# Window attention over 64 tokens, rebuilt to take all 12 heads of a 128-token tile in one turn

## The edit

- One turn is now a tile of 128 tokens with all 12 heads: scores, softmax and probabilities are 128 x 768. There are 32 turns instead of 64 units, and 40 turns with the fill are written out without a loop.
- The scores of a tile are 12 matmuls of 32 rows (two heads) by 64 columns of the array, each streaming 128 columns, into three banks. Keys are placed by 12 DMAs a part. There is one set of score banks, not two.
- x arrives already split into high and low float32r and packed to 128 rows: the patch stage and the router make it (three planes of 128 rows, so those scratch tensors hold twice the bytes), VectorE's split in the attention falls away. Three buffers of x instead of two.
- Queries and keys together are 3 blocks of 128 outputs with 5 float32r matmuls of 256 columns each (15 a part, 24 before); values are 2 blocks of 5 float32r matmuls of 192 columns (10 a part, before 16 float32 matmuls of 96 columns).
- The router's input product goes from 2 float32 matmuls of 512 columns to 5 float32r ones.
- The fold of the norm's shifts into the biases moves from the end of the MLP stage to the end of the patch stage; the gains are folded and split in the MLP stage.
- "cos" keeps its algorithm in a function of its own.

```diff
...
+NT = TOKENS // P
+XRING = 3
+PAIRS = HH // 2
...
-def split_layer(pe, out, lhs, rhs):
-    pairs = [(a[m], b[n]) for a, b in zip(lhs, rhs) for m, n in ((0, 0), (0, 1), (1, 0))]
...
+def packed_rows(pe, out, x, cols, high, low, outs):
+    pairs = ((x[:, 0, cols], high[:, 0, outs]), (x[:, 0, cols], low[:, 0, outs]), (x[:, 2, cols], high[:, 1, outs]),
+             (x[:, 2, cols], low[:, 1, outs]), (x[:, 1, cols], high[:, 0, outs]))
     for n, (a, b) in enumerate(pairs):
         last = pe.matmul(out, a, b, start=(n == 0), stop=(n == len(pairs) - 1))
     return last
...
+                sp.wait_ge(y_stored, 64)
+                for j in range(XRING):
+                    sp.dma_start(w["part_xs"][:, j, :, :].bitcast(F32), y_dram[j]).then_inc(w["tok_x_loaded"][j], 16)
+                sp.wait_ge(rows_placed, 32)
...
+                def fold_columns():
+                    for which in ("tok", "ffn"):
+                        pe.wait_ge(w["done"][which], w["counts"][which])
+                    pe.wait_ge(evacuated, TILES * GROUPS)
+                    jobs = [(R_IN_COL, "r_in", "r_ln", 0, P), *((QK_COL + c, "ffn_qkv", "ln1", c * P, P) for c in range(3)),
+                            *((FC1_COL + k, "fc1", "ln2", k * P, P) for k in range(KM)),
+                            *((V_COL + c, "ffn_qkv", "ln1", 2 * DIM + c * HALF, HALF) for c in range(2))]
+                    for at, name, norm, c0, rows in jobs:
+                        last = layer(pe, ps_patch[0][0:rows, at:at + 1],
+                                     [w[name + "_raw"][0:feature_rows(c), c, c0:c0 + rows] for c in range(2)],
+                                     [w[norm + "_b"][0:feature_rows(c), c:c + 1] for c in range(2)])
+                    last.then_inc(cols_mm, 1)
...
-                            act.activation(yT[:, c, :], ps_h[c][0:HALF, :], ACT.Identity,
-                                           bias=w["ff2_col"][:, c:c + 1]).then_inc(y_ready, 1)
+                            rows, at = (slice(0, P), 0) if c == 0 else (slice(REST, P), 2)
+                            act.activation(yT[rows, at, :], ps_h[c][rows, :], ACT.Identity,
+                                           bias=w["ff2_col"][rows, c:c + 1]).then_inc(y_high, 1)
...
+                    if active(1):
+                        for c in range(2):
+                            wait(dve, y_high, 2 * (i - 1) + c + 1)
+                            if c == 0:
+                                dve.scalar_tensor_tensor(yT[:, 1, :], ps_h[0][:, :], w["ff2_col"][:, 0:1], yT[:, 0, :].bitcast(F32),
+                                                         ALU.add, ALU.subtract).then_inc(y_ready, 1)
+                            else:
+                                dve.scalar_tensor_tensor(yT[0:REST, 2, :], ps_h[1][REST:P, :], w["ff2_col"][REST:P, 1:2],
+                                                         yT[REST:P, 2, :].bitcast(F32), ALU.add, ALU.subtract).then_inc(y_ready, 1)
...
+def window_phase(nc, w, kind, x_dram, res_dram, out_dram, first_group):
+    high, low = w[f"{kind}_qkv_high"], w[f"{kind}_qkv_low"]
+    proj_w = w[f"{kind}_proj"]
+    qk_bias = w["tok_qk_b"] if kind == "tok" else w["ffn_shift"][:, QK_COL:QK_COL + 3]
     row = ROW if kind == "ffn" else DIM
-    score_scale = 1.0 if cos else float(HD) ** -0.5
-    Q0, K0, V0 = 0, DIM, 2 * DIM
+    score_scale = float(HD) ** -0.5
+    L_S, L_SUM, L_T, L_PV, L_OUT, L_V = 3, 4, 5, 6, 7, 3
+    TURNS = NT + L_OUT + 1
+    KEYS = ((0, HALF, 0, 0), (0, HALF, 1, 1), *((1 if n else 0, 32 * n, 2, n - 1 if n else 2) for n in range(4)))
+    KLOADS = 2 * len(KEYS)
...
+        kmask = mem.sb("kmask", [HALF, 2, 2, 2, PART])
+        vblk = mem.sb("vblk", [P, 2, 2, 2, HH, 2 * HD])
+        rowmax = mem.sb("rowmax", [P, PAIRS, 4])
+        shifted = mem.sb("shifted", [P, 2, PAIRS, 4, SEQ])
+        probs = mem.sb("probs", [P, 3, PAIRS, 4, SEQ])
+        total = mem.sb("total", [P, HEADS])
+        rtotal = mem.sb("rtotal", [P, 2, HEADS])
+        probsT = mem.sb("probsT", [P, 2, 2, PAIRS, P])
...
+        ps_s = mem.ps("ps_s", (P, PAIRS, 512))
+        ps_t = [mem.ps(f"ps_t{c}") for c in range(2)]
+        ps_x = mem.ps("ps_x")
+        ps_o = mem.ps("ps_o")
+        ps_r = mem.ps("ps_r")
...
+                def load_keys(j, entries):
+                    for c, row0, chunk, b in entries:
+                        for hh in range(2):
+                            rows = slice(32 * b + HD * hh, 32 * b + HD * (hh + 1))
+                            source = slice(row0 + HD * hh, row0 + HD * (hh + 1))
+                            sp.dma_start(kmask[rows, j % 2, c, hh, :], qk[source, j % 2, chunk, :]).then_inc(kmask_loaded[j % 2], 16)
...
+            @block.tensor
+            def _(pe):
+                def scores(n):
+                    j, t = divmod(n, 2)
+                    if t == 0:
+                        wait(pe, kmask_loaded[j % 2], 16 * KLOADS * (j // 2 + 1))
+                        wait(pe, qk01_ready, 2 * (j + 1))
+                    wait(pe, shift_done, n)
+                    for c in range(2):
+                        for a in range(2):
+                            cols = slice(t * P + a * SEQ, t * P + (a + 1) * SEQ)
+                            for b in range(PAIRS):
+                                rows = span(b, 2 * HD)
+                                last = pe.matmul(ps_s[span(a, SEQ), b, span(c, P)], qk[rows, j % 2, c, cols],
+                                                 kmask[rows, j % 2, c, :, cols], start=True, stop=True)
+                    last.then_inc(scored, 1)
...
+                def project_qk01(j):
+                    wait(pe, x_loaded[j % XRING], 16 * (j // XRING + 1))
+                    wait(pe, qk01_ready, 2 * j)
+                    wait(pe, v_top, 2 * (j - 1))
+                    wait(pe, v_bottom, 2 * (j - 1))
+                    for c in range(2):
+                        last = packed_layer(pe, ps_x[:, span(c, PART)], high, low, x[:, j % XRING, :, :], span(c, P))
+                    last.then_inc(qk01_mm, 1)
+                def project_qk2(i, j):
+                    wait(pe, o_ready, min(i - L_PV + 1, NT))
+                    wait(pe, qk2_ready, j)
+                    packed_layer(pe, ps_o[:, PART:2 * PART], high, low, x[:, j % XRING, :, :], span(2, P)).then_inc(qk2_mm, 1)
+                def project_values(i, j):
+                    wait(pe, qk01_ready, 2 * min((i + 1) // 2, PARTS))
+                    for t in range(2):
+                        last = packed_rows(pe, ps_x[:, span(t, DIM)], x[:, j % XRING, :, :], span(t, P), high, low,
+                                           slice(2 * DIM, 3 * DIM))
+                    last.then_inc(v_mm, 1)
...
+                for i in range(TURNS):
+                    if tile(i, L_S) is not None:
+                        scores(tile(i, L_S))
+                    if tile(i, L_PV) is not None:
+                        mix(i, tile(i, L_PV))
+                    if part_of(i, 0) is not None:
+                        project_qk01(part_of(i, 0))
+                    if part_of(i, L_V) is not None:
+                        project_values(i, part_of(i, L_V))
+                    if tile(i, L_T) is not None:
+                        transposes(tile(i, L_T))
+                    if part_of(i, 1) is not None:
+                        project_qk2(i, part_of(i, 1))
+                    if tile(i, L_PV) is not None:
+                        project(tile(i, L_PV))
...
+            @block.vector
+            def _(dve):
+                dve.memset(oT[HALF:HALF + 1, :, 1, :], 1.0).then_inc(ones_set, 1)
+                for i in range(TURNS):
+                    n = tile(i, L_OUT)
+                    if n is not None:
+                        j, t = divmod(n, 2)
+                        wait(dve, projected, n + 1)
+                        wait(dve, res_loaded[j % 2], 16 * (j // 2 + 1))
+                        wait(dve, stored[j % 2], 16 * (j // 2))
+                        if kind == "tok":
+                            dve.tensor_tensor(outb[:, j % 2, t, :], ps_r[:, 0:DIM], res[:, j % 2, t, :], ALU.add).then_inc(out_ready, 1)
+                        else:
+                            dve.scalar_tensor_tensor(outb[:, j % 2, t, :], ps_r[:, 0:DIM], res[:, j % 2, t, DIM:DIM + 1],
+                                                     res[:, j % 2, t, 0:DIM], ALU.mult, ALU.add).then_inc(out_ready, 1)
+                    n = tile(i, L_S)
+                    if n is not None:
+                        rows = ps_s[:, :, 0:2 * P].rearrange("p b (h k) -> p b h k", k=SEQ)
+                        wait(dve, scored, n + 1)
+                        dve.tensor_reduce(rowmax[:, :, :], rows, AX, ALU.max).then_inc(maxed, 1)
+                        wait(dve, maxed, n + 1)
+                        wait(dve, exped, n - 1)
+                        dve.tensor_tensor(shifted[:, n % 2, :, :, :], rows, rowmax[:, :, :].unsqueeze(3).to_broadcast([P, PAIRS, 4, SEQ]),
```

(171 more changed lines are left out.)

556 lines of the change are left out of this document (253 added, 303 removed).

## The computation

```python
# 64 images x 64 tokens, D = 192, 12 heads of 16, all float32
x = layernorm(patches @ patch_w + patch_b) + pe       # identity
y = gelu(x @ ff1_w + ff1_b) @ ff2_w + ff2_b
qkv = y @ qkv_w + qkv_b
scores = einsum('bwqhd,bwkhd->bwhqk', q, k) * dh ** -0.5
x = softmax(scores) @ v @ proj_w + proj_b + x         # "tok"
x = gelu(x @ ff1_w + ff1_b) @ ff2_w + ff2_b + x
x = cosine_attention(x)                               # "cos", untouched
# routed block
e = gelu(ln(x, r_ln) @ r_in_w.T + r_in_b)             # router, gives bits
xa = ln(x, ln1); q, k, v = xa @ wq.T + bq, xa @ wk.T + bk, xa @ wv.T + bv
s = softmax(einsum('bhqd,bhkd->bhqk', q, k) / 4)
h = x + bits[:, :, 0:1] * (s @ v @ wo.T + bo)         # "ffn"
# ... MLP with fc1, fc2, and a low-rank adapter
```

## Where the time went without the edit

| | |
|---|---|
| median time of 3 runs | 1319.36 us (1319.25 to 1322.31) |
| the profiled execution, its own time | 1315.64 us |
| its span | 1313.2 us |
| its mean granted TensorE clock | 0.969 |
| TensorE busy (matmul) | 1235.2 us, 94% |
| TensorE weight load busy | 944.7 us, 72% |
| VectorE busy | 784.6 us, 60% |
| ScalarE busy | 558.8 us, 43% |
| GpSimd busy | 323.0 us, 25% |

### One profiled run, no edit

One profiled execution on the slowest core, in us unless ns is written; L12 is line 12 of the kernel. 1 busy time (PEld: TensorE's weight loads), 2 busy tenths in 40 slices (PEclk: granted clock), 3 DMA queues, 4 the chain that ended last, 5 costly groups with the idle time before them and its releaser, 6 DMA issues. The chain is left out here.

```text
span 1313.2 us, 29313 instructions
## 1 busy us (share of the span) xinstructions
PE 1235.2 (94%) x9952; PEld 944.7 (72%) x9952; DVE 784.6 (60%) x2065; ACT 558.8 (43%) x1089; POOL 323.0 (25%) x455
## 2 busy tenths in 40 slices
PE   6999997899999899996999997997999998999998
PEld 6999996566666699873555555654666665898997
DVE  3322321788888354444989986665888885455442
ACT  0332332344444444433666665652544443423232
POOL 2221220222222111113444443112222222101001
PEclk8999999999999899997999998998999999999999
DMA  9533211122222111101111112542122222213221
GB/s 245 177 103 114 73 48 36 37 62 61 66 58 56 49 49 48 48 25 32 33 34 36 36 25 78 166 146 50 45 66 67 57 64 56 74 50 86 61 73 39
DMA packets 109104, 89.53 MB, mean 68 GB/s; under 512 B 23465, under 2 KB 103853, under 8 KB 108016
## 3 DMA queue, kind: packets, MB, share of 16 engines
q1 hardware_dynamic: 105712, 85.56, 23.6%
q10 hardware_dynamic: 3328, 3.15, 0.8%
HBM read 47.64 MB, written 28.44 MB: 58 GB/s over the span
## 5 line engine op out<-in xcount | busy, mean ns | idle before, releaser
L940 POOL TENSOR_TENSOR tok_probs<-tok_probs,tok_rtotal 128x384 f32<-128x384 f32 x64 | 53.9, 843 | 148.6 <-DVE tok_rtotal L997 148.6
L940 POOL TENSOR_TENSOR ffn_probs<-ffn_probs,ffn_rtotal 128x384 f32<-128x384 f32 x64 | 54.0, 844 | 147.4 <-DVE ffn_rtotal L997 147.4
L497 DVE TENSOR_TENSOR patch_xr<-patch_ps_patch,weights_patch_b 128x192 f32<-128x192 f32 x32 | 11.4, 357 | 110.6 <-PE patch_ps_patch L208 98.5
L208 PE MATMUL patch_ps_patch<-weights_patch_w,patch_raw 128*128 128x192 f32 x384 | 67.2, 333 | 10.3 <-DMA patch_raw<-in_patches 9.1
L940 POOL TENSOR_TENSOR cos_probs<-cos_probs,cos_rtotal 128x384 f32<-128x384 f32 x64 | 53.4, 834 | 80.4 <-DVE cos_rtotal L997 79.8
L208 PEld LDWEIGHTS patch_ps_patch<-weights_patch_w,patch_raw 128*128 128x128 f32 x384 | 63.6, 194 | 11.6 <-DMA patch_raw<-in_patches 6.6
L208 PE MATMUL last_ps_f<-weights_fc,last_hT 128*128 128x192 f32 x384 | 67.0, 328 | 0.8 <-ACT last_hT L1696 0.8
L208 PEld LDWEIGHTS last_ps_f<-weights_fc,last_hT 128*128 128x128 f32 x384 | 62.2, 190 | 2.6 <-ACT last_hT L1696 1.7
L208 PE MATMUL mlp_ps_f<-weights_ff,mlp_hT 128*128 128x192 f32 x384 | 63.9, 327 | 0.0
L420 PE MATMUL patch_ps_y<-weights_ff,patch_hT 128*128 128x192 f32 x384 | 63.7, 326 | 0.0
L420 PEld LDWEIGHTS patch_ps_y<-weights_ff,patch_hT 128*128 128x128 f32 x384 | 62.8, 190 | 0.7
(11 more groups left out here) (274 smaller groups left out, 3101.0 us busy)
## 6 DMA issues: line engine op xcount, KB each, us to landing
patch_raw<-in_patches SPq DMA_DIRECT2D x8, 1536.0 KB, 7.1
ffn_res<-scratch_zb SPq DMA_DIRECT2D x16, 200.0 KB, 2.6
scratch_x<-patch_x SPq DMA_DIRECT2D x8, 384.0 KB, 3.0
scratch_y<-patch_yT ACTq DMA_DIRECT2D x16, 192.0 KB, 2.7
weights_part_xT<-scratch_y SPq DMA_DIRECT2D x16, 192.0 KB, 2.4
tok_res<-scratch_x SPq DMA_DIRECT2D x16, 192.0 KB, 2.5
tok_kmask<-tok_qkT SPq DMA_DIRECT2D x96, 32.0 KB, 2.0
scratch_x<-tok_outb SPq DMA_DIRECT2D x16, 192.0 KB, 2.0
```

Source lines behind the costliest of these rows:

```text
L208: last = pe.matmul(out, a, b, start=(n == 0), stop=(n == len(lhs) - 1))
L497: dve.tensor_tensor(xr[:, t, :], ps_patch[t % 2][:, 0:DIM], w["patch_b"][:, :], ALU.add).then_inc(evacuated, 1)
L940: pool.tensor_tensor(probs[:, ring, :, :], probs[:, ring, :, :], rtotal[:, ring % 2, :].unsqueeze(2).to_broadcast([P, HH, SEQ]), ALU.mult) ...
```

## Expected

The prediction took TensorE to bound both changed attentions: 32 parts x 2.7 us saved about 86 us, less 18 us for side effects, so 1319 - 68 = 1251 us, range 1222 to 1292.

## Timing with the edit

Change in run time: +2.2%.

The kernel became slower: 1348.57 us (median of four runs, 1346.3 to 1354.43) against 1319.51 us for the kernel before, a ratio of 1.0222 with a 95% interval of 1.0186 to 1.0259. The range that was forecast was 1222 to 1292 us.

The account below looks back on a forecast made before the run.

Parts of the forecast that it names:

- the sum of TensorE's batches: Both changed attentions: TensorE's batches set the stage's time; a 256-token part falls from 12.1 to about 9.4 us.
- 18 us for all side effects: Both attentions: 18 us taken off the saving for longer pipeline fill, single score banks, array shape switches and waits on copies.
- Products packed to 128 rows: Attention: queries and keys 15 matmuls at about 125 ns, saving 1.3 us a part; values 10 at about 120 ns, saving 0.3.
- Scores in 32-row tiles: Attention scores: overlapping row and column groups give 0.85 to 1.2 us a tile against 1.6, saving about 1.1 us a part.
- The way to a slower kernel: Attention scores: row groups don't overlap, a tile takes about 2.6 us, kernel ends near 1345 us; chance of slower 0.10.
- a reduction of 768 elements: Attention, VectorE: estimated 0.95 us, 3.5 us a tile against 4.7 us of TensorE, so VectorE would not cap it.
- Router, folds and doubled stores: Outside the attention products: the router, folds and doubled stores were expected to come out near zero.

## Looking back

### Why the prediction was wrong

The main cause: placing the keys became a serial chain on the path. The keys of eight of the 12 heads leave TensorE only with the third block of each part, and eight small copies, issued by SyncE one behind the other in 4.9 to 5.8 us, must be out and landed before the next scores. With these eight left out, and everything else as in the changed kernel, it took 1203.39 us instead of 1348.57 (the scores of those heads are then wrong); with four of the eight merely issued by a second engine it took 1272.91 us, with the results intact.

- The forecast took a stage's time to be the sum of TensorE's batches and let a part of 256 tokens fall from 12.1 to about 9.4 us. This is the step that failed. The batches did shrink, more than forecast: without the eight copies a part took 8.1 us. But TensorE no longer set the pace. The chain did: 5.8 us of issues and about 1.3 us more until the scores start, then the turn that makes the next third block (7.1 us). In the part that was read this made 14.1 us; over the stage a part took 12.5 us, from the first scores to the last, against 12.3 us before by the same measure. The twelve copies were visible in the diff, and the six of before at about 0.6 us each in the trace; they were left out of the sum.
- The forecast took off 18 us for all side effects and named waits on copies among them. The wait for keys alone was 97.3 us.
- The clock was not in the sum. In the part that was read the granted clock was 1.00 ahead of a wait of 3.1 us and 0.53 in the turn behind it. Of 28 turns behind such waits 21 were slow, 50 us in all. Filling the waits with useless matmuls brought the stage's clock from 0.81 back to 0.96 and the time down by 32 us to 1316.45 us.
  The Trainium skill's page "TensorE: Matmul & The Clock Gate", section "Loop structure matters more than you think", draws this pattern as the bad one: a long DMA wait ahead of each matmul, which then runs slow. This trace agrees for 21 of the 28 turns and not for the 7 others, which took 4.4 us, at a clock of 1.00 where it was read.
- Products packed to 128 rows: forecast 125 ns for a float32r matmul of 256 columns. In order of time they start about 118 ns apart at the full clock. Right.
- Scores in 32-row tiles: forecast 0.85 to 1.2 us a tile if the row groups overlap. At the full clock the batch took 0.61 us from its start to the next batch, 25 ns a record, for the same number of streamed columns that took 1.6 us before. A record lasts 268 ns for 128 columns and lasted 486 ns for 384 (medians), so 128 columns are worth about 109 ns by this estimate; 24 records would then take 2.6 us one after the other and 1.3 us in two column groups. The 0.61 us measured is less than half of that, so the row groups overlap too, and the saving was undersized: 1.0 us a tile, 2.0 us a part, where 1.1 was forecast.
- The way to a slower kernel that the forecast named ended near 1345 us, close to what was measured, but by the wrong road: it had the row groups fail to overlap and a tile's scores take 2.6 us. They took 0.61 us at the full clock and 1.08 us at the slow one. The number agrees by accident.
- VectorE was forecast at 0.95 us for a reduction of 768 elements and as no limit. It took 958 ns, and with the eight copies left out VectorE is busy for 117 of 137 us of "tok". Right, with less room than thought.
- Router, folds and doubled stores were forecast near zero. They cost 18 us, of which the MLP stage, rid of its fold, gave back 1.7. In the router, building the low halves adds two VectorE operations of 0.69 us per group, 11.0 us in all, to a stage where TensorE already waited for VectorE: its wait for those results rose from 3.4 to 9.9 us, and the new input product earned nothing there (TensorE busy for 80.0 us before and 80.4 us after); the stage took 9.1 us more. In the patch stage the bias fold on TensorE (48 records of one column) runs ahead of the last group's hidden layer, which starts at 211.16 us where it started at 205.51, and the last group's values pass through two VectorE operations (1.5 us) that the stores then wait for; the stage took 8.9 us more. These two causes were read from the traces, not tried alone.

Of the 145 us between the changed kernel and the one without the late copies, 92 us are the waits for keys (97.3 us, of which 5.4 are left) and 50 us the slow turns behind them, as read from the traces. The runs without the late copies and with the filled waits are single executions; the changed kernel's own four lie within 8 us, and the kernel before took 1317.29 us beside the experiments and 1319.51 us beside the changed kernel.

### What to carry to other kernels

Count the small copies that a new tiling needs, and ask which result each of them waits for: a copy between partitions costs its issue on one queue, about 0.6 us here whether it moves 32 or 16 KB, and those that start only when the last product of a turn is out add up on the path however idle the DMA engines look (24% here). When TensorE's work in a stage is cut, look for what else has a fixed length per turn; it becomes the pace, and the gaps it leaves also lower the granted clock. Copies moved to a compute engine's queue take that engine's time: with four late copies on ScalarE's queue TensorE waited 32 us for ScalarE's own copies of the output. Still that move won 76 us, as these copies were on the path; moving four copies off the path won nothing and lost 19 us, mostly at a lower granted clock whose cause is open.

### What the runs showed of the hardware

- The time to issue a copy hardly depends on its size: median 593 ns for 32 KB, 589 ns for 16 KB. Eight took 4.9 to 5.8 us to issue one behind the other, while one landed 1.8 us after its issue (median). The Trainium skill's page "DMA: Bandwidth & Descriptors", section "Issuing engines are not separate DMA queues", says that starting DMAs from several engines saves only the sequencers' time, "which is usually small relative to the DMA itself". This case disagrees with "usually small" for copies of this size: one issue was a third of the time to landing, eight were about three times that, and moving four of them to a second engine won 76 us.
- Two engines can issue side by side at nearly the pace of one. With half of the late copies on ScalarE's queue, SyncE and ScalarE each issued four at 294.99 and again at 327.20, and SyncE four alone at 332.61:

```profile
294.99 2.44 SPq L660 DMA_DIRECT2D tok_kmask<-tok_qk  x4
294.99 2.77 ACTq L660 DMA_DIRECT2D tok_kmask<-tok_qk  x4
...
327.20 3.45 SPq L660 DMA_DIRECT2D tok_kmask<-tok_qk  x4
327.20 3.45 ACTq L660 DMA_DIRECT2D tok_kmask<-tok_qk  x4
...
332.61 2.42 SPq L660 DMA_DIRECT2D tok_kmask<-tok_qk  x4
```

  The slower issues at 327.20 do not come from having two engines at it: SyncE alone took 3.41 us for four at 361.42. What slows single batches is not shown.

- Float32 matmuls on 32 rows by 64 columns of the array overlapped so well that 24 records of at least 267 ns each took 0.61 us together.
- Waste can pay: about 80 us of useless matmuls in the gaps made the kernel 32 us faster, as the granted clock no longer fell.
